# Edge softmax of a graph kernel: normalisation, turning and row copies placed one unit of 512 edges further ahead

### Which function is being tuned?

```python
h = jnp.maximum(_layernorm(x, axis=-1), 0.0)
# first layer, on feat = h
w_m = (efeat @ W_msg + b_msg).reshape(E, in_f, -1)
w_a = (efeat @ W_attn + b_attn).reshape(E, in_f, -1)
h_src = feat[src][:, :, None]
e1 = w_m * h_src
e2 = w_a * h_src
seg_max = jax.ops.segment_max(e2, dst, num_segments=N)
ex = jnp.exp(e2 - seg_max[dst])
denom = jax.ops.segment_sum(ex, dst, num_segments=N)
attn = ex / denom[dst]
ft = jax.ops.segment_sum(e1 * attn, dst, num_segments=N)
return ft.sum(axis=1)
```

### Which lines change?

In VectorE's loop, sum and cent of the next iteration move from unit 0 to unit 3 of the iteration before, sq and sqsum from unit 1 to unit 0, and out from the first place of unit 2 to the second place of unit 1. On ScalarE the reciprocal deviation moves from unit 1 to unit 0, and the two row copies from unit 3 and the next unit 0 to units 2 and 3. On TensorE the turnings move from units 2 and 3 to units 1 and 2. The number and the shapes of the instructions stay the same.

```diff
--- before.py
+++ after.py
@@ -509,13 +509,11 @@
                         reciprocal(g - 2)
                     if u == 0 and i + 1 < NI:
                         stage_ef(i + 1)
-                    if u == 3 and i + 1 < NI:
-                        copy_rows(i + 1, 0)
+                    if u >= 2 and i + 1 < NI:
+                        copy_rows(i + 1, u - 2)
                     if g + 1 < NG:
                         copy_hb(g + 1)
-                    if u == 0 and 1 <= i < NI:
-                        copy_rows(i, 1)
-                    if u == 1 and i + 1 < NI:
+                    if u == 0 and i + 1 < NI:
                         layernorm_rstd(nc, act, ls, i + 2, epsc, vs[:, :], lnv[:, :], rs[:, :])
                     if u == 0 and 0 <= i - 2 < NI:
                         copy_f(i - 2)
@@ -573,9 +571,9 @@
                         products(g + 1)
                     if u == 1 and 0 <= i - 1 < NI:
                         sums(i - 1, 0)
+                    if u == 1 and i + 1 < NI:
+                        transposes(i + 1, 0)
                     if u == 2 and i + 1 < NI:
-                        transposes(i + 1, 0)
-                    if u == 3 and i + 1 < NI:
                         transposes(i + 1, 1)
                     if u == 3 and 0 <= i - 1 < NI:
                         sums(i - 1, 1)
@@ -673,30 +671,31 @@
 
                 for name in ("sum", "cent", "sq", "sqsum", "out"):
                     norm(0, name)
-                small = (("sum", "cent", None), ("sq", "sqsum", None), ("out", None, None), (None, None, None))
+                small = (("sq", "sqsum"), (None, "out"), (None, None), ("sum", "cent"))
                 for g in range(NG + 2):
                     i, u = g // U, g % U
-                    here = [name for name in small[u]]
+                    here, at = small[u], i + (2 if u == 3 else 1)
                     if g < NG:
                         e2_in(g)
                     if g >= 2:
                         s_scan(g - 2)
-                    if here[0]:
-                        norm(i + 1, here[0])
+                    if here[0] and g > 0:
+                        norm(at, here[0])
                     if g < NG:
                         e1_in(g)
                     if g >= 2:
                         weigh(g - 2)
                     if g < NG and g >= U and u < 2:
                         carry(g)
+                    if g == 0:
+                        for name in ("sum", "cent", "sq"):
+                            norm(1, name)
                     if here[1]:
-                        norm(i + 1, here[1])
+                        norm(at, here[1])
                     if g < NG:
                         max_scan(g)
                     if g >= 2:
                         n_scan(g - 2)
-                    if here[2]:
-                        norm(i + 1, here[2])
                     if g < NG:
                         difference(g)
```

### What did one profiled run look like?

The page is one execution under the profiler, slowest core; times in us unless marked ns, Lnnn a source line. Parts: engine busy times, 40 slices in busy tenths (PEclk is TensorE's granted clock), DMA queues, the critical chain, the costliest instruction groups (busy, mean ns, idle before and its releaser), DMA issues. The chain is left out here.

```text
span 2940.8 us, 23949 instructions
## 1 busy us (share of the span) xinstructions
PE 1689.8 (57%) x6027; PEld 1002.0 (34%) x6027; DVE 1793.2 (61%) x2543; ACT 992.6 (34%) x2013; POOL 2157.1 (73%) x2183
## 2 busy tenths in 40 slices
PE   1778777877778777875222232256666554333444
PEld 0444444444444444443111121233333332222222
DVE  2999999999999999996455544422222232222221
ACT  0666666666666666663000000000000001111111
POOL 5677777777777777765777777577777777777773
PEclk9999999999999999999999999966565655555555
DMA  4322111111111111110121121110001112222221
GB/s 146 95 69 69 30 30 30 22 30 30 30 22 30 30 30 22 30 27 4 19 21 21 20 21 21 21 27 13 14 14 13 14 20 75 71 82 79 73 75 49
DMA packets 192260, 113.23 MB, mean 39 GB/s; under 512 B 137789, under 2 KB 169202, under 8 KB 191102
## 3 DMA queue, kind: packets, MB, share of 16 engines
q1 hardware_dynamic: 128374, 91.62, 11.3%
q0 software_dynamic: 63200, 19.82, 6.0%
q10 hardware_dynamic: 552, 0.27, 0.0%
HBM read 72.02 MB, written 39.52 MB: 38 GB/s over the span
## 5 line engine op out<-in xcount | busy, mean ns | idle before, releaser
L544 PE MATMUL p_hb<-rows,wts 16*128 16x512 f32 x392 | 403.0, 1129 | 266.2 <-ACT rows L464 266.2
L403 POOL DMA_INDIRECT x_all<-in_x,src_t x392 | 377.1, 962 | 138.0 <-issue 137.2
L1003 POOL DMA_INDIRECT ag_tab<-ag_all,row_t x392 | 385.8, 984 | 119.5 <-issue 118.0
L990 POOL DMA_INDIRECT stage_all<-a_tab,g_all x392 | 369.8, 943 | 136.4 <-issue 119.2
L762 POOL DMA_INDIRECT g_all<-f_tab,src_t x392 | 375.9, 959 | 119.8 <-issue 119.8
L418 POOL DMA_INDIRECT f_tab<-f_all,row_t x392 | 384.2, 980 | 101.1 <-issue 71.3
L553 PE MATMUL p_wm<-rows,wts 17*128 17x512 f32 x392 | 401.5, 1125 | 13.3 <-DVE e L610 13.3
L549 PE MATMUL p_e<-rows,wts 17*128 17x512 f32 x392 | 402.9, 1129 | 2.0 <-ACT al L480 2.0
L563 PEld LDWEIGHTS p_f<-out_sum,ratio 128*128 128x128 f32 x1568 | 344.1, 332 | 85.0 <-issue 84.0
L563 PE MATMUL p_f<-out_sum,ratio 128*128 128x16 f32 x1568 | 344.7, 370 | 10.1 <-ACT f_all L498 7.3
L427 POOL TENSOR_TENSOR ratio<-n,rec 128x512 f32<-128x512 f32 x196 | 249.0, 1270 | 122.4 <-issue 70.2
(11 more groups left out here) (130 smaller groups left out, 3047.5 us busy)
## 6 DMA issues: line engine op xcount, KB each, us to landing
mask_b<-mask_d SPq DMA_DIRECT2D x49, 512.0 KB, 3.9
ag_tab<-zeros SPq DMA_DIRECT2D x8, 1568.0 KB, 8.0
x_all<-ag_tab SPq DMA_DIRECT2D x24, 512.0 KB, 4.2
f_tab<-none_rows SPq DMA_DIRECT2D x8, 833.0 KB, 8.4
x_all<-f_tab SPq DMA_DIRECT2D x24, 272.0 KB, 3.1
x_all<-in_x,src_t POOLq DMA_INDIRECT x392
f_tab<-f_all,row_t POOLq DMA_INDIRECT x392, 2.1
g_all<-f_tab,src_t POOLq DMA_INDIRECT x392, 2.5
```

What stands on the lines that cost most here:

```text
L403: pool.indirect_dma_start(x_all[:, k, :], None, x, bass.IndirectOffsetOnAxis(ap=src_t[:, k:k + 1], axis=0)) \
L544: nc.tensor.matmul(p_hb[:, :], wts[H0:SK, cols], rows[H0:SK, i % 2, q, :], start=True, stop=True).then_inc(hb_ready, 1)
L990: pool.indirect_dma_start(stage_all[:, k, F:LK], None, a_tab, bass.IndirectOffsetOnAxis(ap=g_all[:, k, F:XW].bitcast(i32), axis=0)) \
L1003: pool.indirect_dma_start(ag_tab, bass.IndirectOffsetOnAxis(ap=row_t[:, k:k + 1], axis=0), ag_all[:, k, :], None) \
```

### How fast was the old version?

| what | before |
|---|---|
| median of three | 2941.05 us (2937.97 to 2945.87) |
| profiled execution, its own time | 2943.35 us |
| span of the profile | 2940.8 us |
| busy in the span | TensorE 1689.8, VectorE 1793.2, ScalarE 992.6, GpSimd 2157.1 us |
| VectorE busy in 700 to 1000 us | 291.69 of 300 us |
| TensorE, ScalarE, GpSimd busy there | 238.06, 192.34, 231.83 us |
| granted TensorE clock there | 1.00 |

### Did it help?

The edit saved 2.4% of the run time.

| | before | changed |
|---|---|---|
| median of four runs | 2942.25 us | 2871.15 us (2863.35 to 2876.75) |
| ratio, 95% interval | | 0.9757 (0.9734 to 0.9781) |
| span of the profile | 2940.8 us | 2864.6 us |
| period of one iteration, 700 to 728 us | 26.64 us | 25.09 us |

The changed kernel is 71.1 us faster by the medians. The time is gained in the softmax stage: its last ratio product starts at 1370.94 us before and at 1297.89 us after, 73.05 us earlier.

What follows compares the result with a forecast made beforehand. VectorE was taken as the limit before, GpSimd (some 25.2 us per iteration) after. VectorE's 0.75 and 1.03 us savings, capped by GpSimd at 1.45 to 1.5 us, over 48 iterations gave about 71 us: 2870 us, between 2855 and 2910.

Steps and rivals of the forecast that it cites:

- the collision: Softmax normalisation: VectorE's centring, slowed by GpSimd's simultaneous ratio product, would fall from 1295 ns to about 0.26 us, saving 1.03 us.
- The late hb: Softmax iteration: VectorE waits for copy hb, delayed by ScalarE's row copy; earlier row copies would save 0.75 us per iteration.
- the two savings: VectorE's iteration in softmax: 0.75 us (hb wait) and 1.03 us (centring) taken off 26.64 us, leaving about 24.86 us.
- GpSimd's cap: Softmax iteration: GpSimd's sixteen row transfers and four ratio products need some 25.2 us, limiting the saving to 1.45 to 1.5 us.
- The feared delays: Units 3 and 0: earlier turnings and row copy make hb late by 2.7 us, about 2985 us; slower given 0.03.
- The 15 us: Gain left if the summing of squares on VectorE is held up by GpSimd's late ratio, as centring was.

### Why the prediction held in its time, and where its reasons were off

The prediction was 2870 us (2855 to 2910); measured were 2871.15 us.

**The main cause.** The change opened a ring in which GpSimd and VectorE held each other, and GpSimd's own 25.1 us per iteration became the limit. Before the change an iteration took 26.64 us because VectorE's centring step (the subtraction of the row mean) stood still until GpSimd's ratio product was over, and because a later ratio product could not come earlier than VectorE let it. Timeline of the kernel before, 703 to 730 us:

```profile
703.21 1.27 POOL L427 TENSOR_TENSOR ratio<-n,rec 128x512 f32<-128x512 f32 x1
...
703.32 1.33 DVE L274 SCALAR_TENSOR_TENSOR l_cc<-l_sm,x_all 128x128 f32<-128x128 f32 x1
...
712.12 1.25 DVE L652 TENSOR_TENSOR_SCAN n<-al,n,p_p 128x512 f32<-128x512 f32 x1
...
712.47 0.98 POOL L403 DMA_INDIRECT x_all<-in_x,src_t  x1 [0.30 <-issue]
...
713.55 1.26 POOL L427 TENSOR_TENSOR ratio<-n,rec 128x512 f32<-128x512 f32 x1
...
729.84 1.28 POOL L427 TENSOR_TENSOR ratio<-n,rec 128x512 f32<-128x512 f32 x1
...
729.96 1.32 DVE L274 SCALAR_TENSOR_TENSOR l_cc<-l_sm,x_all 128x128 f32<-128x128 f32 x1
```

VectorE works without a wait from the end of centring (704.65) to the end of a scan (713.37), 8.72 us. The ratio product at 713.55 needs that scan and starts 0.18 us behind it; the ratio product before it, at 707.18, had been held in the same way, with GpSimd idle for 1.55 us. From 713.55 GpSimd shows only its usual spacing between instructions and reaches the ratio product of the collision 16.29 us later, at 729.84. Centring ends with that product, 1.44 us after its start, at 731.28. The ring adds up to 8.72 + 0.18 + 16.29 + 1.44 = 26.63 us, while VectorE alone needs 24.75 us and GpSimd alone 25.1 us. It closes because VectorE, with a wait of 0.75 us for hb on its way, is back at centring 25.31 us after the last one's end and GpSimd at that ratio product after 25.19 us, so that centring comes 0.12 us too late. The changed kernel repeats every 25.09 us, with GpSimd free of waits.

**The collision.** The prediction read the long centring as a collision with GpSimd's ratio product. That was right: in all the 43 iterations of the kernel before in which they met it ended 0.15 to 0.17 us after the ratio and took 1.30 to 1.34 us, but for 1.63 and 1.44 us in two, and it took 0.28 us where they did not meet. With centring moved by one instruction, ahead of the ratio, the kernel took 2901.25 instead of 2943.18 us, a period of 25.79 us. So the collision taken away alone gave 0.85 us per iteration, less than the 1.03 us that the prediction put on it. The steps held up were centring and squaring, which read both operands from SBUF; the sum, which reads one, took 0.26 us inside a ratio product (at 718.48 us, with the normalisation alone moved). The Trainium skill, page "SBUF — State Buffer", section "Who interferes with whom", says that a VectorE instruction with two SBUF inputs contends with a GpSimd instruction that reads SBUF, and that a reduction on trn2 does not; these runs agree, with 1.32 against 0.28 us and the unhindered 0.26 us.

**The late hb.** The prediction was right that hb, ScalarE's copy of the repeated features, came late because of the row copy. But it took VectorE for the limit before the change and gave the 0.75 us wait for hb and the 1.03 us of the collision as two savings to be added. This is the step that failed. With nothing but the first row copy moved ahead of a reciprocal, and centring in its old place, the wait went, centring then began 1.64 us before the ratio, and the kernel took 2870.04 us: all of the gain from one of the two. The wait was what carried centring into the ratio. The reverse does not hold: with centring moved alone the wait stayed at 0.75 us and 30 us of the gain were missing. With the normalisation alone moved, and turnings and row copies in their old places, the kernel took 2888.28 us and VectorE waited 0.35 us for hb. The gains of the row copy alone, 73 us, and of the normalisation alone, 55 us, add up to far more than the 71 us of the whole change.

**The limit after the change.** The prediction capped the saving by GpSimd at about 25.2 us per iteration and put VectorE alone at 24.86; measured are 25.09 and 24.75. The saving per iteration was 26.64 - 25.09 = 1.55 us where 1.45 to 1.5 was said; the prediction took 0.1 us of usual spacing off GpSimd's wait of 1.55 us, and that spacing in front of a ratio product is 0.04 us at most. The time came out although the two savings had been added wrongly, because their sum lay beyond GpSimd's cap: 24.86 us had only to lie below 25.2. So the right time says nothing for that sum. That the cap is GpSimd was shown by leaving out one of its eight scatters: 2854.32 us, with VectorE at 24.75 us per iteration. The Trainium skill, page "Perfetto Trace Analysis", section "Identifying the Most-Contended Engine", takes the share of busy time of VectorE, ScalarE and GpSimd to find the bottleneck. Here it points to the wrong engine, and the measurement decides: VectorE showed 300.00 of 300 us and GpSimd 247.31, and taking work from GpSimd made the kernel 17 us faster.

**Centring after the change.** It was forecast at 0.26 us, as the ratio of its unit would be over. In the run it took 0.62 us from 284 us on: VectorE, the faster of the two, catches up with GpSimd until they meet again. It cost no time, because only the faster engine waits.

**The feared delays.** The earlier turnings and row copies did not make hb late: VectorE shows no wait for it in the changed kernel. The summing of squares was not held up either (0.27 us). Squaring was, in two of the first iterations (1.36 us at 90.04, 0.43 us at 115.89), and then no more. The 15 us that the prediction left for a held-up summing of squares do not follow from its own terms: 24.86 + 1.03 = 25.89 us would leave 0.75 us per iteration, 36 us over 48 iterations.

### What carries over to other kernels?

When two engines both show waits or stretched instructions in every iteration and neither is full, look for a ring between them, and compare the period with what each engine does in the iterations in which they do not meet. In such a ring the savings do not add: one wait taken away can move the engines' phase and remove the other cost as well, so the smallest move is worth trying alone, as here two lines on ScalarE gave the same time as the whole change. A busy row may hold waiting, so compare the duration of one instruction with that of its like before calling its engine the limit.

### What was not expected of the hardware?

The ring holds itself: the end of centring stays 0.15 to 0.17 us behind the end of the ratio for about 1100 us, and all but two of the periods lie between 26.62 and 26.66 us. In two iterations the records have centring start first, by 0.21 us at 143.56 and by 0.01 us at 889.84, and it still waited to the end of the ratio. Timeline of the kernel before, 143 to 146 us:

```profile
143.56 1.63 DVE L274 SCALAR_TENSOR_TENSOR l_cc<-l_sm,x_all 128x128 f32<-128x128 f32 x1
143.77 1.27 POOL L427 TENSOR_TENSOR ratio<-n,rec 128x512 f32<-128x512 f32 x1
```

The Trainium skill, page "SBUF — State Buffer", section "Who interferes with whom", says that issue order decides which of the two blocks. By the recorded starts it was the other way here by 0.21 us; whether the recorded start of centring is the moment at which it claims the ports was not tried.
